# Normalisations by VectorE in three-operand operations, another cut of the expert chunks, and own buffers for the last seven blocks' results

## The diff under test

- The two normalisations of each epilogue no longer go through ScalarE. VectorE computes (y - mean) * scale and then times rstd plus the residual (or plus the shift), each as one scalar_tensor_tensor, in place of ScalarE's normalisation and VectorE's product and sum. The count of VectorE's operations stays; the operations on GpSimd that made -mean and -mean * rstd go.
- Chunks are of 3, 3, 3, 3, 2, 2 blocks, where they were of 3, 3, 3, 3, 3, 1. There are 170 tiles before and after. The fifth chunk (blocks 12 and 13, 23 tiles) gets 16 ticks of step 12 and 7 of step 13, the sixth (blocks 14 and 15, 23 tiles) the next 23 ticks; before, the fifth (31 tiles) and the sixth (15) both lay in step 13.
- Results of blocks 9 to 15 go to buffers of their own, in the room of `h_T` that is no longer read, and their stores come after the last tick. Block 9 is gathered between the scatters of blocks 14 and 15; the others behind the last fill.
- Queries, scores, their maximum and exponentials for a thirteenth scan step that doesn't exist, and the values that only it would read, are left out. In step 12 the epilogue's ticks for PE and ACT are 8, 9 and 12, where they were 16, 17 and 18.

```diff
-CHUNKS = ((0, 3), (3, 3), (6, 3), (9, 3), (12, 3), (15, 1))
+CHUNKS = ((0, 3), (3, 3), (6, 3), (9, 3), (12, 2), (14, 2))
 NCH = len(CHUNKS)
...
     3: ((10, 2, 14), (11, 2, 14), (12, 2, 3)),
-    4: ((13, 0, 31),),
-    5: ((13, 31, 15),),
+    4: ((12, 5, 16), (13, 0, 7)),
+    5: ((13, 7, 23),),
 }
-COMBINE = {5: (0, 1), 6: (2,), 8: (3, 4), 9: (5,), 11: (6, 7), 12: (8,), 13: (9, 10, 11, 12, 13, 14)}
-REST = (15,)
+COMBINE = {5: (0, 1), 6: (2,), 8: (3, 4), 9: (5,), 11: (6, 7), 12: (8,)}
+OWN = 9
...
+def epilogue_ticks(s):
+    return (5, 8, 9, 12) if s == FINAL else (EPI_NORM, EPI_COLS, EPI_LOGITS, STEP0 + TB)
 OUT, HIDDEN, RELU, OUTPUT, DONE = 1, 2, 3, 4, 5
...
+        def results(blk, k, g):
+            if blk < OWN:
+                return yc[:, blk % 2, k, g, :]
+            return h_T[:, 2 * (blk - OWN) + k, D * g:D * (g + 1)]
         wq_sb = sb("wq_sb", [128, D])
...
         s_give = [sem(f"s_give{q}") for q in range(RING)]
-        s_yc = [[sem(f"s_yc{b}_{g}") for g in range(G)] for b in range(2)]
+        s_yc = [[sem(f"s_yc{b}_{g}") for g in range(G)] for b in range(2 + NBLK - OWN)]
         s_cmb = sem("s_cmb")
...
                     sp.dma_start(out[GB * g:GB * (g + 1), TB * blk:TB * (blk + 1), :],
-                                 yc[:, blk % 2, 0, g, :]).then_inc(s_out[blk % 2], 16)
+                                 results(blk, 0, g)).then_inc(s_out[blk % 2], 16)
...
                         store_tile(TILE_AT[u - DONE - 1])
-                    if s <= FINAL:
-                        if comb and t == 10:
-                            store_result(comb[0])
-                    elif t in (18, 26, 34):
-                        store_result(comb[(t - 18) // 8])
-                if s < FINAL:
+                    if comb and t == 10:
+                        store_result(comb[0])
+                if s + 1 < FINAL:
                     store_values(s)
...
                 pool.tensor_tensor(rstd[:, :], mv[:, :, 1], eps_t[:, 0:G], ALU.add).then_inc(s_var, 1)
-                pool.tensor_tensor(nmean[:, :], mv[:, :, 0], minus1[:, :], ALU.mult).then_inc(s_var, 1)
-                pool.wait_ge(s_var, 3 * n_th - 1)
-                pool.tensor_tensor(rstd[:, :], rstd[:, :], mhalf[:, 0:G], ALU.pow).then_inc(s_var, 1)
-                pool.wait_ge(s_var, 3 * n_th)
-                pool.tensor_tensor(nmr[:, :], nmean[:, :], rstd[:, :], ALU.mult).then_inc(s_rs, 1)
+                pool.wait_ge(s_var, n_th)
+                pool.tensor_tensor(rstd[:, :], rstd[:, :], mhalf[:, 0:G], ALU.pow).then_inc(s_rs, 1)
...
-                b, n_th = blk % 2, CHUNK_OF[blk]
+                b, n_th = blk % 2 if blk < OWN else 2 + blk - OWN, CHUNK_OF[blk]
                 pool.wait_ge(s_yslot, n_th + 1)
...
                     pool.wait_ge(s_give[q], 16 * ring_uses(TILE0[n_th + 1], q, RING))
-                if blk >= 2:
+                if 2 <= blk < OWN:
                     pool.wait_ge(s_out[b], 16 * G * (blk // 2))
...
                         at = y_slots[:, k, G * blk + g:G * blk + g + 1]
-                        pool.indirect_dma_start(yc[:, b, k, g, :], None, y_dram[0:128 * TILE0[n_th + 1], :],
+                        pool.indirect_dma_start(results(blk, k, g), None, y_dram[0:128 * TILE0[n_th + 1], :],
                                                 bass.IndirectOffsetOnAxis(at, 0)).then_inc(s_yc[b][g], 16)
...
             scatter(NBLK - 2, (1,))
-            fill(NCH - 2)
+            gather(OWN)
             scatter(NBLK - 1)
             fill(NCH - 1)
-            for blk in COMBINE[FINAL + 1] + REST:
+            for blk in range(OWN + 1, NBLK):
                 gather(blk)
...
-            def scale_attn(blk, groups):
-
-                if 0 in groups:
-                    act.wait_ge(s_rs, 2 * blk + 1)
-                for g in groups:
-                    act.activation(z_sb[:, g, :], ps_epi[:, D * g:D * (g + 1)], ACT.Identity,
-                                   scale=rstd[:, g:g + 1], bias=nmr[:, g:g + 1]).then_inc(s_z, 1)
-
-            def normalise(blk, g):
-                if g == 0:
-                    wait_apart(act, s_rs, 2 * blk + 2)
-                act.activation(z_sb[:, g, :], x_sb[:, blk, g, :], ACT.Identity,
-                               scale=rstd[:, g:g + 1], bias=nmr[:, g:g + 1]).then_inc(s_xn, 1)
-
             def h2_cols(blk):
...
             def body(s, blk, done, scan):
+                e_norm, e_cols, e_logits, e_end = epilogue_ticks(s)
+                more = scan and s + 1 < FINAL
                 for t in range(ticks_of(s) if s is not None else TICKS):
...
                             old_rows(s, (t - OLD) // 8)
-                        if t == NEXT_Q:
+                        if t == NEXT_Q and more:
                             queries_out(s + 1)
                     if blk is not None:
-                        if t == STEP0 + TB:
+                        if t == e_end:
                             top_exp(blk)
...
                                 tanh_values(blk + 1, (blk + 1) % NSLOT, done)
-                        if t in (STEP0, STEP0 + 1):
-                            scale_attn(blk, range(2 * (t - STEP0), 2 * (t - STEP0) + 2))
-                        if EPI_NORM <= t < EPI_NORM + G:
-                            normalise(blk, t - EPI_NORM)
-                        if t == EPI_LOGITS:
+                        if t == e_logits:
                             h2_cols(blk)
-                    if scan and t == STEP0 + TB:
+                    if more and t == STEP0 + TB:
                         window_exp(s + 1)
...
             def body(s, blk, scan):
+                e_norm, e_cols, e_logits, e_end = epilogue_ticks(s)
+                more = scan and s + 1 < FINAL
                 for t in range(ticks_of(s) if s is not None else TICKS):
...
                             weigh_old(s, t - OLD)
-                        if t == NEXT_Q:
+                        if t == NEXT_Q and more:
                             queries(s + 1)
...
                             values_cols(s)
-                            scores(s + 1)
-                            for half in range(2):
-                                values_rows(s, half)
+                            if more:
+                                scores(s + 1)
+                                for half in range(2):
+                                    values_rows(s, half)
                     if blk is not None:
...
                             y_to_rows(blk)
-                        if t == EPI_COLS:
+                        if t == e_cols:
                             h2_to_cols(blk)
-                        if t == EPI_LOGITS:
+                        if t == e_logits:
                             logits(blk)
-                        if t == STEP0 + TB:
+                        if t == e_end:
                             rank(blk)
...
                 if P_SCALE <= p < P_SCALE + 8:
-                    dve.wait_ge(s_z, G * blk + g + 1)
-                    dve.tensor_tensor(z_sb[:, g, :], z_sb[:, g, :], g_scale[:, g, :], ALU.mult).then_inc(s_zg, 1)
+                    if g == 0:
+                        dve.wait_ge(s_mvv, 2 * G * blk + G)
+                    dve.scalar_tensor_tensor(z_sb[:, g, :], ps_epi[:, D * g:D * (g + 1)], mv[:, g, 0:1],
+                                             g_scale[:, g, :], ALU.subtract, ALU.mult).then_inc(s_zg, 1)
                 g = p % 8 // 2
                 if P_RES <= p < P_RES + 8:
+                    if g == 0:
+                        dve.wait_ge(s_rs, 2 * blk + 1)
                     dve.wait_ge(s_zg, G * blk + g + 1)
-                    dve.tensor_tensor(x_sb[:, blk, g, :], z_sb[:, g, :], x_sb[:, blk, g, :], ALU.add).then_inc(s_x1, 1)
+                    dve.scalar_tensor_tensor(x_sb[:, blk, g, :], z_sb[:, g, :], rstd[:, g:g + 1], x_sb[:, blk, g, :],
+                                             ALU.mult, ALU.add).then_inc(s_x1, 1)
                 if P_STATS <= p < P_STATS + 8:
...
                 if P_MOD <= p < P_MOD + 8:
-                    dve.wait_ge(s_xn, G * blk + g + 1)
-                    dve.tensor_tensor(z_sb[:, g, :], z_sb[:, g, :], cb_row[:, g, :], ALU.mult).then_inc(s_h2a, 1)
+                    if g == 0:
+                        dve.wait_ge(s_mvv, 2 * G * blk + 2 * G)
+                    dve.scalar_tensor_tensor(z_sb[:, g, :], x_sb[:, blk, g, :], mv[:, g, 0:1], cb_row[:, g, :],
+                                             ALU.subtract, ALU.mult).then_inc(s_h2a, 1)
                 if P_SHIFT <= p < P_SHIFT + 8:
...
                         dve.wait_ge(s_sc[blk % 2], 128 * (blk // 2))
+                    if g == 0:
+                        dve.wait_ge(s_rs, 2 * blk + 2)
                     dve.wait_ge(s_h2a, G * blk + g + 1)
-                    m = dve.tensor_tensor(h2_rows[:, blk % 2, g, :], z_sb[:, g, :], sb_row[:, g, :], ALU.add)
+                    m = dve.scalar_tensor_tensor(h2_rows[:, blk % 2, g, :], z_sb[:, g, :], rstd[:, g:g + 1],
```

(23 more changed lines are left out.)

## The program it belongs to

```python
h = _layernorm(x) * (1 + ca) + sa
# attention: a scan over positions 64..255; each new value v_i enters the
# window of 64 that the next position looks at
def step(buf, q_i):
    ki = concatenate([buf, zeros], axis=1)
    alpha = softmax(einsum('bwd,d->bw', q_i[:, None, :] * ki, w2_w) + w2_b[0])
    v_i = einsum('bwd,bw->bd', ki, alpha)
    return concatenate([buf[:, 1:, :], v_i[:, None, :]], axis=1), v_i
y = tanh(v_local) * h + h
x = x + ga * (layernorm(y) * ln_g + ln_b)
h = _layernorm(x) * (1 + cb) + sb
# 8 experts, 128 -> 512 -> 128, the best two of each token
topk_scores, topk_idx = top_k(h @ router_w + router_b, 2)
out_e = relu(h @ W1[e] + b1[e]) @ W2[e] + b2[e]
x = x + gb * (sum over the two of gate * out_e)
```

## The kernel as it stood

| | |
|---|---|
| time, median of 3 runs | 1029.78 us (1029.31 to 1031.88) |
| the profiled execution | 1026.25 us, its span 1024.3 us |
| granted TensorE clock, mean | 0.80 of full speed |
| TensorE matmuls busy | 692.6 us (68%) |
| VectorE busy | 653.4 us (64%) |
| ScalarE busy | 445.0 us (43%) |
| GpSimd busy | 411.9 us (40%) |
| chain that ended last | PE 46%, DVE 24%, POOL 7%, SyncE's queue 7% |

### Profiler output for the unedited kernel

How to read it: one execution, slowest core, us unless ns; L and a number is a source line. 1 busy time by engine, 2 the same in 40 slices (tenths; PEclk the granted TensorE clock), 3 DMA queues, 4 the chain that set the end, 5 groups by cost and what they waited for, 6 DMA issues and landing times.

```text
span 1024.3 us, 26663 instructions
## 1 busy us (share of the span) xinstructions
PE 692.6 (68%) x8094; PEld 614.0 (60%) x8094; DVE 653.4 (64%) x3280; ACT 445.0 (43%) x1541; POOL 411.9 (40%) x575
## 2 busy tenths in 40 slices
PE   2227223269697887878796959788797964998860
PEld 2116122158577676767685858667686953898750
DVE  6492555985858686787968586887677675031033
ACT  0332211326363555545372726355564732565440
POOL 6491144722030514533332533351463236742064
PEclk9556655669888888889696979788898996899995
DMA  9940000134141434434343614243463532766552
GB/s 173 141 122 17 0 21 21 38 80 131 38 134 48 127 94 115 115 100 118 80 119 85 169 42 142 67 132 107 111 175 78 137 94 68 218 191 192 152 148 57
DMA packets 116381, 107.39 MB, mean 105 GB/s; under 512 B 15985, under 2 KB 88625, under 8 KB 116242
## 3 DMA queue, kind: packets, MB, share of 16 engines
q1 hardware_dynamic: 104242, 84.30, 33.0%
q0 software_dynamic: 9920, 20.34, 6.7%
q10 hardware_dynamic: 2080, 1.05, 0.3%
HBM read 75.22 MB, written 27.26 MB: 100 GB/s over the span
## 4 chain that ended last, share of the span: by engine, by line
PE 46%; DVE 24%; POOL 7%; SPq 7%; issue 6%; ACT 6%; DMA 3%; ACTq 0%; POOLq 0%; DVEq 0%
PE ps_h L975 14%; PE ps_y L993 10%; PE ps_wide L928 6%; SPq L399 3%; PE ps_y L994 2%; PE ps_wide L950 2%; PE ps_wide L943 2%; POOL yc L630 2%; DVE prod L1439 2%; PE ps_x L968 2%; PE ps_scan L908 2%; POOL x_sb L581 2%; DVE col L1446 2%; ACT hid L757 2%; PE ps_wide L872 1%
## 5 line engine op out<-in xcount | busy, mean ns | idle before, releaser
L975 PE MATMUL ps_h<-x_T,w_cur 128*128 128x128 f32 x1360 | 206.1, 299 | 10.1 <-issue 5.9
L975 PEld LDWEIGHTS ps_h<-x_T,w_cur 128*128 128x128 f32 x1360 | 180.8, 206 | 37.9 <-issue 27.2
L757 ACT ACTIVATE hid<-ps_h,b_sb 128x128 f32<-128x128 f32 x680 | 195.3, 378 | 7.6 <-issue 7.1
L993 PE MATMUL ps_y<-w_sb,hid 128*128 x1360 | 184.2, 279 | 19.0 <-ACT y_out L765 18.3
L993 PEld LDWEIGHTS ps_y<-w_sb,hid 128*128 128x128 f32 x1360 | 166.7, 193 | 24.3 <-issue 24.1
L630 POOL DMA_INDIRECT yc<-y_dram,y_slots x128 | 123.5, 965 | 135.1 <-DMA out_dram<-yc 56.4
L593 POOL TENSOR_TENSOR rstd<-mv,eps_t 128x4 f32<-128x4 f32 x32 | 6.4, 200 | 380.6 <-DVE mv L1164 301.6
L609 POOL DMA_INDIRECT xs_dram<-h_rows,slots x128 | 129.2, 1009 | 46.0 <-issue 43.3
L744 ACT ACTIVATE wgt<-cross 128x1 f32<-128x1 f32 (+3 forms) x192 | 61.9, 322 | 117.7 <-DVE cross L1451 60.3
L1437 DVE SCALAR_TENSOR_TENSOR prod<-wgt,cross 128x1 f32<-128x1 f32 (+3 forms) x192 | 33.1, 172 | 122.0 <-ACT wgt L744 119.5
L968 PE MATMUL ps_x<-ident,xg 128*128 128x128 f32 x170 | 52.0, 306 | 66.6 <-ACT x_T L750 53.1
(11 more groups left out here) (220 smaller groups left out, 1354.7 us busy)
## 6 DMA issues: line engine op xcount, KB each, us to landing
w_cur<-in_L_ffn_W_dram SPq DMA_DIRECT2D x170, 256.0 KB
xg<-xs_dram SPq DMA_DIRECT2D x170, 64.0 KB
y_dram<-y_out SPq DMA_DIRECT2D x170, 64.0 KB
x_sb<-in_L_attn_feature_dram SPq DMA_DIRECT2D x32, 128.0 KB, 10.7
out_dram<-yc SPq DMA_DIRECT2D x64, 64.0 KB
ring_rows<-v_rows SPq DMA_DIRECT2D x48, 64.0 KB
w_sb<-in_L_ffn_W_dram SPq DMA_DIRECT2D x8, 256.0 KB, 4.5
xs_dram<-h_rows,slots POOLq DMA_INDIRECT x128
```

The lines of the kernel that those rows point to most:

```text
L757: m = act.activation(hid[:, i % 2, f, :], ps_h[:, i % 2, 128 * f:128 * (f + 1)], ACT.Relu, bias=b1_sb[:, e, f:f + 1])
L975: m = pe.matmul(ps_h[:, i % 2, 128 * f:128 * (f + 1)], w1_cur[:, i % WRING, 128 * f:128 * (f + 1)], x_T[:, i % 2, :], start=True, stop=True)
L993: pe.matmul(ps_y[:, 0:128], hid[:, i % 2, f, :], w2_sb[:, e, f, :], start=(f == 0), stop=False)
```

## Measured

New time over old: 0.9478, so faster.

The changed kernel takes 975.30 us (median of 4 runs, 974.72 to 979.47) against 1029.55 us before (1028.69 to 1031.88): a ratio of 0.9478, 95% interval 0.9448 to 0.9509, or 54 us less. Forecast were 993 us, with 977 to 1012 us: the direction was right, the gain was too small by 18 us, and the range was missed by 1.7 us.

What follows compares the result with a forecast made beforehand. Scan and expert tiles together were taken to pace the kernel until 836 us, with the gain behind that. Terms 32 + 3 + 2 + 2 = 39 us, 37 trusted, gave 993 us, range 977 to 1012 us.

Steps and rivals of the forecast that it cites:

- the stretch behind the scan: After block 15's tanh: 16 of the last 46 tiles move into step 12, so the tiles end 32 us sooner.
- the last 46 tiles: Behind the scan: starting near 843 us, at 2.3 us each plus 8 us for the epilogue, they end near 957 us.
- 16 gathers stand behind the last tile: Kernel's end: 16 gathers at 1.25 us remain, a 5.7 us result wait goes, a 2.4 us store wait remains: 3 us less.
- the first three blocks lose two ScalarE hops each, 2 us together: Ahead of the scan: normalisations leaving ScalarE save two hops in each of three blocks, 2 us in all.
- I take zero: Twelve scan steps: VectorE's longer operations cost 13 us at worst, paid back by ScalarE's exponentials waiting less; net zero.
- the left-out work for a thirteenth scan step: Ahead of step 12: dropping the work for the window that doesn't exist gives about 2 us.
- The other side: TensorE waits in step 12 for block 15's epilogue, last chunk starts late, VectorE's 13 us paid: 1040 us; slower 0.03.
- the discount from 39 to 37 us: Whole kernel: the terms sum to 39 us of gain, of which the prediction trusted 37 us.

## Review

### Why the prediction was wrong: it gave the normalisations 2 of the 28.9 us that they carry

The measured gain is 54 us (1029.6 to 975.3 us), and it has three parts of which none is small. Taken back one at a time in the changed kernel, the normalisations cost 28.9 us (1004.2 us), the new cut of the chunks (the groups of blocks whose expert tiles run together) 17.7 us (993.0 us), and the own buffers with their late stores 15.0 us (990.3 us). The second figure may be some 2 us too large, since the kernel before, too, was 2 us slower beside it. These add up to about 60 us, more than the gain, because they lean on one another: the normalisations alone, added to the kernel before, gave 15.8 us only.

The range was missed because the normalisations were priced at 2 us in all: 2 us ahead of the scan and nothing within it. Measured, they gave 15.8 us alone and 28.9 us in the changed kernel: 10.6 us ahead of the scan, most of the 8.1 us within it, and 12 us in the stretch behind it.

- Right: the stretch behind the scan is the place of the largest gain. In the old kernel TensorE was busy 14.1 of 33 us beside the last block's epilogue (block 15, in step 12, the step after the scan), and the last tile ended at 989.9 us. The forecast took 32 us off up to the last tile, and the traces show 32.9 us (162.8 to 129.9 us, counted from block 15's tanh, where the scan is over).
- Right in size partly by luck: the forecast had the last 46 tiles start 16 us after that tanh and take 114 us (46 at 2.3 us, plus 8 us for the epilogue). They start 11.3 us after it and take 118.5 us. From 861 us on they come at 2.3 us each, as forecast; beside the epilogue they are slower than the 8 us allowed. The two misses cancel.
- Wrong in its makeup: those 32 us were put down to the chunks and the stores alone. With all but the normalisations changed, the stretch is 141.9 us, so 21 us are theirs, and 12 us are the normalisations'. With the normalisations of block 15 alone handed back to ScalarE it was 141.6 us, and the kernel took 986.2 us, 9 to 11 us more. The cause is the queue: ScalarE takes its instructions in order, stands 3.8 and 5.6 us for GpSimd's rstd and its product with the mean, and behind it stand the copies that the expert tiles need, so TensorE waits 4.9 and 3.1 us, and its clock is granted at 0.53 of full speed over 14.9 us where it was 0.77. For the rows of block 15 itself, which the longer chain delays, TensorE waited 1.8 us there and 3.0 us in the changed kernel. Eight ScalarE operations a block of about the same length (0.48 us), at the same ticks but waiting for nothing, left this stretch at 129.6 us: it is the wait in the queue that costs, not the work.
- Right: 16 gathers stand behind the last tile, and a wait for a stored result goes away. The forecast was 3 us, the traces show 2.7 us (34.4 to 31.7 us). What it didn't see is that the new chunks need the own buffers: with two shared buffers 26 gathers come after the last tile, and this part is 41.3 us.
- Wrong, the failed step: "the first three blocks lose two ScalarE hops each, 2 us together". They lose 3.5 us each, 10.6 us together (68.2 to 57.6 us), and as much with the normalisations alone. The step came to 0.33 us a hop, less than one ScalarE operation of 0.45 us, and left out the chain. Twice a block VectorE had waited 2.3 us, from the end of the statistics, for GpSimd's four operations (1.7 us) and then for ScalarE's first (0.45 us); it now starts its first product at once, under GpSimd's 1.01 us power, and waits 0.49 and 0.17 us for rstd. The trace of the kernel before has these rows in the timeline of a block without a scan, and the forecast didn't follow them.
- Wrong, the other failed step: over the scan steps VectorE's growth (13 us at worst) and ScalarE's relief were set equal, "I take zero". The stretch is 8.1 us shorter (654.3 to 646.2 us). Putting the same load back on ScalarE, with nobody waiting for it, made it 656.9 us: the relief is worth 10.7 us. The growth was smaller and mostly free. From 0.28 to 0.34 us an operation, it made VectorE busy about 9 us more in the stretch (11.6 us in all, of which 2.8 us come without the normalisations, too, with 22 more instructions). Yet with the load back the stretch was only 1.6 us longer than in the kernel with the old normalisations and everything else changed (655.3 us), and 2.6 us longer than in the kernel before, about what single traces scatter by. VectorE's waits for ScalarE's exponentials were 119.5 us before, 102.0 us after, and 106.9 us with the load; which other waits make up the rest was not separated. The Trainium skill ("PSUM — Partial Sum Buffer", Engine vs sequencer instructions) says that ScalarE's queue is strictly first in, first out; the tail with block 15 by ScalarE agrees, where a tile's copy starts at 830.90 us, only once the normalisation ahead of it has run, which had waited 5.6 us.
- Not isolated: the left-out work for a thirteenth scan step, forecast at 2 us. The last scan step is 1.0 us shorter (58.6 to 57.6 us); with the normalisations alone moved it stayed at 58.5 us, so that 1.0 us comes from the rest of the change, but no run took this part away by itself.
- The other side did not come: in step 12 TensorE stood 3.0 us for block 15's rows and 1.5 us for its routing sums, and it was busy 76.6 of the 80.9 us from 861 us to the last tile.

In the sum, 37 us were forecast and 54 measured. Of the 17 us between them, 8.6 us lie ahead of the scan, 6.1 us within it (8.1 us, where 2 us were forecast for the left-out work), 0.6 us in the tail, and 2 us are the discount from 39 to 37 us.

### What to carry to other kernels

Price moving an operation off an in-order engine by the chain it stands in, row by row from the producer's end to the consumer's end, not by its own length; and ask what stands behind it in the queue while it waits: eight operations that wait for another engine cost 9 to 11 us here once expert tiles stood behind them. When work is moved forward into an idle stretch, look at the buffers that its results go to as well: with two shared ones ten more gathers fell behind the last tile, for 9.6 us.

### What the runs showed of the hardware

- VectorE's scalar_tensor_tensor on 128x128 float32, with a scalar per partition, took 342 to 346 ns with its first operand in PSUM or in SBUF alike, against 282 ns for tensor_tensor. The Trainium skill ("VectorE: DVE Perf Modes", The TRN2 errata) gives (N + 151) / 0.96 ns for the latter; for N = 128 that is an estimate of 291 ns, and the 282 ns agree within 4%.
- Where TensorE waited more, its clock rose later. With block 15's normalisations by ScalarE the granted clock read 0.53 over the 14.9 us from the last tanh on, and eight matmuls still took 2.05 us at 832 us, after waits of 4.9 and 3.1 us: that is the level of 1.2 GHz, since eight such matmuls take 1.06 to 1.14 us where the granted clock reads 1.00. In the changed kernel, busy 12.4 of those 14.9 us instead of 8.4, it read 0.77, and 1.00 over the next 21 us, the level of 2.4 GHz, where the other kernel read 0.85.
